# Two layers on one core: 64-row score matmuls, exponentials before output splits, two sets of gate tensors

**Profile.** One profiled execution on the slowest core, in us unless ns is written; L12 is line 12 of the kernel. 1 busy time (PEld: TensorE's weight loads), 2 busy tenths in 40 slices (PEclk: granted clock), 3 DMA queues, 4 the chain that ended last, 5 costly groups with the idle time before them and its releaser, 6 DMA issues.

```text
span 2114.8 us, 33769 instructions
## 1 busy us (share of the span) xinstructions
PE 1781.4 (84%) x10700; PEld 1519.5 (72%) x10700; DVE 1195.4 (57%) x2603; ACT 961.9 (45%) x2799; POOL 1101.8 (52%) x820
## 2 busy tenths in 40 slices
PE   3995899987968999997299993976999998459996
PEld 2895788877956777776288882755777777348886
DVE  5447788766465777776333336025677777623333
ACT  1352455542436777766033334053677776313332
POOL 7616554448145555643778722114556544486932
PEclk8998899987989999999599996987999999779998
DMA  7341000013320000010344422000000001234522
GB/s 225 98 141 48 13 26 11 22 28 115 121 66 13 26 13 12 18 40 21 112 162 147 165 61 62 0 1 13 21 13 13 25 5 40 66 129 135 181 69 75
DMA packets 111636, 134.97 MB, mean 64 GB/s; under 512 B 20113, under 2 KB 97425, under 8 KB 111249
## 3 DMA queue, kind: packets, MB, share of 16 engines
q1 hardware_dynamic: 86128, 98.35, 14.8%
q10 hardware_dynamic: 19232, 18.09, 2.6%
q0 software_dynamic: 6144, 16.79, 2.5%
HBM read 105.67 MB, written 27.53 MB: 63 GB/s over the span
## 4 chain that ended last, share of the span: by engine, by line
PE 57%; DVE 17%; ACT 13%; issue 6%; POOL 4%; DMA 1%; ACTq 1%; DVEq 0%; SPq 0%; POOLq 0%
PE psum L76 17%; PE psum L78 16%; PE psum L77 16%; ACT d2a_pr L1319 4%; ACT d1a_pr L1319 4%; PE psum L1562 2%; DVE d1a_pT_lo L1407 2%; POOL scattered L466 2%; DVE d2a_pT_lo L1407 2%; DVE x L492 1%; PE psum L1195 1%; DVE d2a_kT_lo L1363 1%; DVE d1a_kT_lo L1363 1%; ACT d2a_kT_hi L1291 1%; ACT d1a_kT_hi L1291 1%
## 5 line engine op out<-in xcount | busy, mean ns | idle before, releaser
L1070 POOL TENSOR_TENSOR d2a_pr<-d2a_pr,d2a_col 128x512 f32<-128x512 f32 x64 | 93.9, 1467 | 154.4 <-DVE d2a_col L1432 154.4
L1070 POOL TENSOR_TENSOR d1a_pr<-d1a_pr,d1a_col 128x512 f32<-128x512 f32 x64 | 93.9, 1466 | 154.4 <-DVE d1a_col L1432 154.4
L1319 ACT ACTIVATE d1a_pr<-psum,d1a_col 128x128 f32<-128x128 f32 (+1 forms) x256 | 104.1, 419 | 36.5 <-DVE d1a_col L1413 35.6
L1319 ACT ACTIVATE d2a_pr<-psum,d2a_col 128x128 f32<-128x128 f32 (+1 forms) x256 | 104.1, 419 | 36.5 <-DVE d2a_col L1413 35.6
L1667 DVE TENSOR_TENSOR d2m_hf<-psum,d2m_relu 128x512 f32<-128x512 f32 x46 | 31.8, 692 | 148.3 <-ACT d2m_relu L1613 148.3
L1667 DVE TENSOR_TENSOR d1m_hf<-psum,d1m_relu 128x512 f32<-128x512 f32 x46 | 31.8, 692 | 148.2 <-ACT d1m_relu L1613 148.2
L263 PE MATMUL psum<-ident,xn 128*128 128x128 f32 x128 | 32.0, 428 | 97.2 <-DVE xn L211 64.8
L1527 POOL TENSOR_TENSOR d2m_wts_lo<-raw,d2m_wts_hi 128x2048 fp32r<-128x2048 f32 x24 | 110.4, 4599 | 1.9
L1527 POOL TENSOR_TENSOR d1m_wts_lo<-raw,d1m_wts_hi 128x2048 fp32r<-128x2048 f32 x24 | 110.4, 4599 | 1.9
L1070 POOL TENSOR_TENSOR a_pr<-a_pr,a_col 128x512 f32<-128x512 f32 (+1 forms) x32 | 46.9, 1467 | 115.4 <-DVE a_col L1432 115.4
L263 PEld LDWEIGHTS psum<-ident,xn 128*128 128x128 f32 x128 | 23.3, 213 | 104.2 <-DVE xn L211 47.3
(11 more groups left out here) (551 smaller groups left out, 7224.5 us busy)
## 6 DMA issues: line engine op xcount, KB each, us to landing
raw<-in_L_ffn_w SPq DMA_DIRECT2D x48, 1024.0 KB
s_xg<-scattered SPq DMA_DIRECT2D x46, 128.0 KB, 2.3
mixed<-s_y SPq DMA_DIRECT2D x46, 128.0 KB, 1.7
raw<-in_L_ffn_wq SPq DMA_DIRECT2D x16, 256.0 KB, 3.0
raw<-in_L_ffn_wo SPq DMA_DIRECT2D x16, 256.0 KB, 2.7
d1m_xg<-scattered ACTq DMA_DIRECT2D x23, 128.0 KB, 2.1
mixed<-d1m_y ACTq DMA_DIRECT2D x23, 128.0 KB, 1.8
d2m_xg<-scattered ACTq DMA_DIRECT2D x23, 128.0 KB, 2.2
```

The lines of the kernel that those rows point to most:

```text
L1070: gp.tensor_tensor(p, p, self.col[:, u % self.SLOTS, 3, :].unsqueeze(2).broadcast_to([P, HG, k]), ALU.mult).then_inc(self.p_ready, 1)
L1319: i = a.activation(self.pr[:, slot, h, 0:k], scores[:, h, :], ACT.Exp, scale=self.scale if self.rope else 1.0, bias=self.col[:, slot, 1, h ...
```

**Timings so far.**

| | us |
|---|---|
| time, median of 3 runs (range) | 2115.97 (2113.43 to 2119.34) |
| profiled execution, its own time / span | 2116.98 / 2114.8 |
| TensorE matmul, busy in the span | 1781.4 (84%) |
| VectorE | 1195.4 (57%) |
| ScalarE | 961.9 (45%) |
| GpSimd | 1101.8 (52%) |
| 812.0 to 822.4, two tiles of d1's attention: TensorE / VectorE / ScalarE | 10.06 / 7.83 / 7.46 |
| the same window one period later | 10.06 / 7.83 / 7.46 |

**Computes.**

```python
x = x + 0.5 * moe_swiglu(layernorm(x))          # s1: 8 experts, top 2, F = 176, shared expert 704, sigmoid gate
x = x + window_attention(layernorm(x))          # a0: 16 heads of 128, rope
x = x + 0.5 * moe_swiglu(layernorm(x))          # s2
x = x + 0.5 * decoder(layernorm(x))             # d1
x = x + gated_recurrence(layernorm(x))          # rg: R = 320
x = x + 0.5 * decoder(layernorm(x))             # d2

def decoder(x):                                 # causal attention, 32 heads of 64 on 8 K/V heads
    h = x + attention(rmsnorm(x, ln1_w), wq, wk, wv, wo)
    return h + moe_relu(rmsnorm(h, ln2_w))      # 8 experts, top 2, F = 1024

def gated_recurrence(x):
    h = silu(x @ w1.T + b1)
    h = conv1d(h, conv_w, dilation=2) + conv_b              # 4 taps
    r, i = sigmoid(h @ wa.T + ba), sigmoid(h @ wx.T + bx)
    log_a = -8 * r * softplus(lam)
    a, b = exp(log_a), sqrt(max(1 - exp(2 * log_a), 0)) * (i * h)
    h = scan(h_t = a_t * h_(t-1) + b_t)
    return h @ w2.T + b2
```

**Patch.**

- Decoder attention: K is held once, and each head's scores come from a matmul over the 64 rows of its head, the two row halves alternating and writing to two banks; the scores wait for all exponentials of the tile before. ScalarE takes the exponentials before the high part of the outputs, and VectorE the reciprocal before their low part. The high and low part of K are one operation each.
- First layer's mixture: units of the shared expert run at seven points of VectorE's routing (`meanwhile`), counting on TensorE moves from unit 0 to unit 3 without waiting for the slots, the scatter comes one weight piece earlier, and the first gathered results are added before the last low part.
- Decoder mixture: the first gathered results are scaled and added by GpSimd in two operations, the second by VectorE.
- Recurrence: two sets of gate tensors; weights split in two places and partly by other engines; the last row block's states split in halves by ScalarE and VectorE; statistics of the next norm after each output sum.
- Start: the zero fills of the two scratch tensors wait for the input's load.

```diff
 # Attention.tensor, scores, decoders only
-            for b in range(2):
-                ge(pe, self.exp_ready, 2 * n + b - 1)
...
-                    product(nc, out[:, 2 * b:2 * b + 2, :], qkT[:, b, u * P:(u + 1) * P],
-                            self.kT[:, self.buffer(parity), :, keys], True, False)
+            if not self.rope:
+                ge(pe, self.exp_ready, 2 * n)
+                for m in range(2):
+                    for x, y, first in (("hi", "lo", True), ("lo", "hi", False), ("hi", "hi", False)):
+                        for b in range(2):
+                            rows = slice(b * self.d, (b + 1) * self.d)
+                            q = {"hi": self.qkT.hi, "lo": self.qkT.lo}[x][rows, self.buffer(parity), m, u * P:(u + 1) * P]
+                            key = {"hi": self.kT.hi, "lo": self.kT.lo}[y][rows, self.buffer(parity), keys]
+                            nc.tensor.matmul(out[:, 2 * b + m, :], q, key, start=first and m == 0, stop=False,
+                                             skip_group_check=True)
 # Attention.scalar
+                if u < NT and not self.rope:
+                    exps(g, u)
                 if lagged(self.PV_LAG):
...
                         i = a.activation(self.oT.hi[to], src, ACT.Copy)
                     i.then_inc(self.oT_hi, 1)
                 turned(item)
-                if u < NT:
+                if u < NT and self.rope:
                     exps(g, u)
 # Attention.vector, ahead of the low part of oT
+                if u < NT and not self.rope:
+                    dve.wait_ge(self.exp_ready, 2 * n + 2)
+                    v.reciprocal(self.col[:, slot, 3, :], self.col[:, slot, 2, :]).then_inc(self.inv_ready, 1)
 # SwigluMixture.tensor
-                if counting and j == 0:
+                if counting and j == self.COUNT_AT:
                     self.router.count(pe)
-                    pe.wait_ge(*self.router.slots_ready(1))
 # SwigluMixture.vector
+        def meanwhile():
+            j = begun[0]
+            hidden(self.units[0][j])
+            if j:
+                low(self.units[0][j - 1])
+            begun[0] += 1
+
+        self.router.vector(dve, self, meanwhile)
 # ReluMixture.gpsimd, after gather
+        g.tensor_tensor(back, back, self.router.share[:, 0, :].unsqueeze(2).broadcast_to([P, NT, C]),
+                        ALU.mult).then_inc(self.first_scaled.sem, 1)
+        pool.wait_ge(*self.first_scaled(1))
+        g.tensor_tensor(c.x[:, :, :], back, c.x[:, :, :], ALU.add).then_inc(self.added.sem, 1)
 # GatedRecurrence
-            ge(act, self.scanned, q)
-            for m, (to, bias) in enumerate(((self.r, 2), (self.i, 3))):
+            ge(act, self.scanned, q - 1)
+            for m, (to, bias) in enumerate(((self.r[q % 2], 2), (self.i[q % 2], 3))):
+        for half in range(2):
+            act.wait_ge(self.scanned, NR - 1 + half + 1)
+            cols = slice(half * BANK, (half + 1) * BANK)
+            a.activation(self.hp.hi[:, NR - 1, cols], self.states[:, (NR - 1) % 2, cols], ACT.Copy).then_inc(self.last_hi, 1)
 # Setup.blank
+        act.wait_ge(self.x_loaded, 16)
         act.wait_ge(self.hres_zero, 1)
```

**After the run.** The edit hardly moved the run time (+0.4%).

| | before | after |
|---|---|---|
| time, median of 16 runs (range), us | 2117.47 (2113.43 to 2123.72) | 2126.15 (2122.48 to 2129.48) |
| span of the profiled execution, us | 2114.8 | 2123.9 |
| TensorE matmul busy, us | 1781.4 | 1763.5 |
| VectorE / ScalarE / GpSimd busy, us | 1195.4 / 961.9 / 1101.8 | 1154.8 / 938.5 / 1125.2 |

The ratio is 1.004, with a 95% interval of 1.0032 to 1.0048. Three of the four engines have less to do than before, and the kernel is slower.

What follows compares the result with a forecast made beforehand. Decoder attention was taken as bound by TensorE and an equally long ScalarE-VectorE loop. Terms of +36, -22, -16 and +3 us, additions even, summed to +1 us, less possible overlap: forecast 2114 us, no change, range 2085 to 2138.

Steps and rivals of the forecast that it cites:

- the case given the best chance, faster (0.40): Decoder attention: ScalarE and VectorE's loop hides the moved splits, period stays 10.40 us or gains; kernel near 2080 us, chance 0.40.
- the sum of +1 us: Whole kernel: attention +36, first layer's mixtures -22, recurrence -16, zero fills +3, decoders' additions even, less what overlapping may add.
- the decoders' additions: Decoder mixtures: moving and splitting the additions of gathered results was forecast to come out even.
- TensorE busy 10.06 of 10.40 us, but not the only limit: Mid decoder attention: TensorE looks full, but a ScalarE-VectorE handoff loop, returning every two query tiles, takes the same 10.40 us.
- 0.7 us a period forecast for TensorE's shorter scores: Decoder attention: halved score columns save about 0.7 us a period on TensorE alone, if the two 64-row matmuls overlap.
- 10.97 us a period, +36 us for both stages: Decoder attention: reordering lengthens the ScalarE-VectorE loop from 10.40 to about 10.97 us, some 18 us per decoder over 28 periods.
- -22 us for the first layer's mixtures: First layer's mixtures: shared expert units fill TensorE's idle routing, 10 us each, twice, plus 1 us each for earlier additions.
- zero fills' wait for the input (+3 us forecast): Kernel start: the zero fills wait for the input, costing 3 us.
- -16 us in the recurrence: Recurrence: sigmoids not waiting, 3.7 us twice; last states lose most of GpSimd's 1.89 and 2.35; about 2 us at start.

**Why the prediction missed: the attention's loss was seen but priced low, and three other terms were off.**

The prediction was 2114 us, no change, from 2085 to 2138; measured were 2126.15 against 2117.47, 0.4% slower (1.0032 to 1.0048). The time is inside the range, but the kernel didn't stay within 0.3%, and the case given the best chance, faster (0.40), isn't what happened either. That the sum of +1 us came within 8 us of the measured +9 is luck in part: three terms were too favourable by about 9, 9 and 10 us, and the fourth, the decoders' additions, was too unfavourable by 18.5 us and made up for two of them. In kind two steps failed: TensorE was taken for the limit while the first layer's mixtures route, where GpSimd's weight splits and scatter were; and GpSimd's large split beside VectorE was put at nothing. Of the attention's loss only the size was off, 36 us against 45.

**The main cause.** The kernel is slower because in both decoder attentions ScalarE now takes the exponentials before the high part of the outputs, so that VectorE's low part comes after them instead of beside them. The loop in which the two engines hand work to each other takes 11.09 us for every two query tiles, where it took 10.40, and the two stages are 19.7 and 25.3 us longer. With only the old order put back into the changed kernel the period is 9.89 us and the kernel takes 2060.4 us; with only the new order put into the kernel before, the period is 11.62 and the kernel takes 2188.1 us. The other changes together are a gain of about 57 us on the kernel before, and the order costs 66 us of the result.

**TensorE busy 10.06 of 10.40 us, but not the only limit: right.** That step carried the forecast. TensorE's own work fell, the scores of an odd tile from 1.90 to 1.31 us, and the period still rose. In the changed kernel TensorE is busy 9.90 of 11.09 us and every wait of ScalarE in the loop ends on VectorE. The 0.7 us a period forecast for TensorE's shorter scores came: with the old order put back it is busy for 9.36 us of a period instead of 10.06.

**10.97 us a period, +36 us for both stages: right in kind, too small.** The loop was added up from the durations of the kernel before; not every term of that sum is given, so which of them was short can't be told. It measured 11.09, and the two stages lost 45 us. Of the missing 9 us, 0.12 us in each of the 56 periods explains 7; the rest wasn't taken apart, and in two other traces with the same attention the second stage was 1.6 and 2.1 us shorter.

**-22 us for the first layer's mixtures, -19 with the zero fills: about -10 was measured.** It supposed that TensorE, idle during the routing, bounds the stage. The routing is filled, but the sparse part waits for scattered rows: GpSimd's weight splits and scatter, then the load that SyncE issues behind weight loads. TensorE stood 12.37 us there in s1. This is read from the chain of waits and was not tested by a run. GpSimd was busy for 21.5 of the 22 us of the routing in the kernel before too, so the trace at hand already had an engine there that the change did not relieve. The sparse part began 7.0 us earlier in s1 and 3.9 in s2, and the stages gained 9.2 and 0.9 us; in three other traces with the same mixtures s1 gained 7.1 to 8.7. In the second half of s2, 2.3 us of the 3 that were taken back stand in one gather issue of GpSimd, 3.29 us instead of 0.95, beside the additions that were moved ahead of it; that the one caused the other wasn't tested, and in the kernel before the last gather issue also ran beside the first additions and took 0.95 us. The zero fills' wait for the input (+3 us forecast) shows as 2.7 us in the start of the norm's reciprocal, and faster normalizing operations (2.72 us instead of 7.04) gave that back.

**Decoder additions come out even: right for the second decoder (+0.1 us), wrong for the first (-18.6 us), the largest miss of a term.** In the first decoder the gathered results are there early, and the kernel before added them only after the last store, which took 6.84 us, and then slowly: GpSimd's split of the convolution weights ran beside them, and the first eight additions took 7.00 us, the next eight 3.24. After the change the additions that are left on VectorE start 11.7 us earlier against the last expert output and take 6.9 us less, which makes up the 18.6. Part of it only moved the hold by GpSimd's split into the next stage. With VectorE's wait for the stores put back the changed kernel took 2134.0 us, 7.9 more.

**-16 us in the recurrence: -5.9.** The shorter gate loop came (26.7 to 20.2 us from the first sigmoids to the third), the end too. The term that the sum put at nothing was GpSimd's work beside VectorE's: moving the split of the convolution weights wholly to GpSimd, beside the norm, held VectorE, and eight normalizing operations took 15.61 us instead of 2.68. The kernel before already had such a case, the 7.00 us for eight additions. Where the split was over before the norm, in the run with VectorE's wait for the stores put back, the recurrence took 130.3 us, 19.9 less than before, so the recurrence's other terms, taken together, were not put too high. With that split delayed past the norm they took 3.48, but later ones were held in turn, and the kernel took 2120.8 us, 5.3 less. The Trainium skill, page "GPSIMD Engine Reference", section 8, says that GpSimd shares its SBUF interfaces with VectorE and contends with its instructions in a 2-port mode or with two SBUF inputs. The trace agrees in that those held have SBUF operands alone; whether the normalizing operations, with one tensor input each, ran in a 2-port mode no row shows.

**What to carry to other kernels.**

When an engine looks full, walk the handoffs once round the loop as well: a reordering that removes a wait of one engine (1.71 us here) may put work of another after the event that it used to run beside. Look as well at which other engine is full where one stands idle: GpSimd was, during the routing. Judge each of several changes made at once by the stage's own length between fixed marks. Here 45 us lost in two stages and 36 gained in the others showed as 0.4%, and the one reordering was worth more than all the rest.

**What the runs showed of the hardware that was not expected.**

- One large elementwise operation of GpSimd (128x3200, 5.57 and 6.92 us) holds VectorE operations of 0.3 to 0.7 us until it ends or nearly so: with both parts beside them eight took 15.61 us instead of 2.68, and in another run five took 16.26 us. Delaying it moved the hold to other operations, 8.07 us for two.
- Two 64-row matmuls of 256 columns on different row halves and banks run together: pairs start about 0.12 us apart, as single ones of 128 rows do. The Trainium skill, page "TensorE: Matmul & The Clock Gate", Part 3, tells of matmuls in distinct row groups running concurrently; the trace agrees, with 0.12 us a pair. With 128 columns the pairs start no closer:

```profile
821.07 0.28 PE L1192 MATMUL psum<-d1a_kT_hi,d1a_qkT_lo 64*128 64x128 f32 x2
821.19 0.28 PE L1192 MATMUL psum<-d1a_kT_hi,d1a_qkT_hi 64*128 64x128 f32 x2
821.30 0.27 PE L1192 MATMUL psum<-d1a_kT_lo,d1a_qkT_hi 64*128 64x128 f32 x2
```

These rows of the changed kernel's timeline of TensorE are an even tile's scores, which therefore gained next to nothing from the split into row halves (six pairs at 0.11 to 0.12 us, where six single matmuls of 256 columns took 0.12 each).
